# Skip term, normalisation and output products of a recurrent stage, placed anew between TensorE, VectorE and ScalarE

## The diff under test

The skip term D * xs is no longer two matmuls with a diagonal matrix that begin the accumulation of y. Two VectorE instructions in "gated" add it, from PSUM into a new tile yD, and the gate then reads yD; the y region of PSUM is free again after these two. Silu writes B and C into tiles of their own in two instructions of 64 partitions, and VectorE's copy of C goes away. VectorE's normalise of unit U + 1 in the even half becomes normalise of unit U + 2 in the odd half before, behind the statistics and ahead of the gate. On TensorE the output products ("output", with the sums of squares) come behind "carried" in both halves, and in the odd half behind the X1 projection as well.

```diff
@@ -1011,9 +1011,6 @@
         for hh in range(2):
             rows = slice(64 * hh, 64 * hh + 64)
             link(v.tensor_copy(mem.Dcol[rows, :, c], raw[rows, 2, :, 2 * c + hh]))
-    for l in range(L):
-        for c in range(2):
-            link(v.tensor_scalar(mem.diagD[:, l, c, :], mem.ident[:], mem.Dcol[:, l, c:c + 1], None, ALU.mult))
 
 
 RESET, NO_LIMIT = -30000.0, -1e30
@@ -1094,8 +1091,8 @@
     s = {n: mem.sem("m_" + n) for n in (
         "cw_in prep_step wx_ready bn merged var_ready rstd_ready xn_ready xT_mm xnT_sb xh_sb xl_sb conv_mm silu_sb dt_mm "
         "x4_ready ax_ready u_ready a_ready cu_mm cu_sb aT_mm high_sb low_sb blk_ready blkU_ready ab_mm scan_ready carry_mm g_mm "
-        "g21_sb e_ready xs_mm dtx_ready dtxw_ready M_ready M21_ready y_mm y2_ready sq_ready sum_ready so_mm ms_ready rs_ready "
-        "x_done ct_ready dt_step pads").split()}
+        "g21_sb e_ready xs_mm dtx_ready dtxw_ready M_ready M21_ready y_mm skip_ready y2_ready sq_ready sum_ready so_mm ms_ready rs_ready "
+        "x_done dt_step pads").split()}
 
     def unit_tiles(M):
         return 4 * (M % 4)
@@ -1146,8 +1143,8 @@
                                      m.blkA[:, half * 512:half * 512 + 512], start=True, stop=True)
                 last.then_inc(s["ab_mm"], 1)
                 wait(pe, s["M_ready"], g)
-                B, C = m.BC[0:64, M % 2, :], m.CT[:, M % 2, :]
-                pe.wait_ge(s["ct_ready"], M + 1)
+                B, C = m.B[:, M % 2, :], m.C[:, M % 2, :]
+                pe.wait_ge(s["silu_sb"], 5 * M + BC + 1)
                 t0, t1 = slice(p * 256, p * 256 + P), slice(p * 256 + P, p * 256 + 256)
                 for i, (rows, cols) in enumerate(((t0, t1), (t0, t0), (t1, t1))):
                     at_ = (256, 0, P)[i]
@@ -1235,18 +1232,15 @@
                 par, l = g % 2, M // 4
                 pe.wait_ge(s["M21_ready"], g + 1)
                 pe.wait_ge(s["dtxw_ready"], g + 1)
-                wait(pe, s["y2_ready"], g)
+                wait(pe, s["skip_ready"], 2 * g)
                 dtx, dtxw, Mx, M21 = m.dtx[:, par, :], m.dtxw[:, par, :], m.M[:, par, :], m.M21[:, par, :]
-                for c in range(2):
-                    pe.matmul(Yp[:, c * 256:c * 256 + 256], mem.diagD[:, l, c, :], m.xs[:, M % 2, c, p * 256:p * 256 + 256],
-                              start=(c == 0), stop=False)
                 for c in range(2):
                     for i in range(2):
                         for hh in range(2):
                             h = 2 * c + hh
                             pe.matmul(Yp[64 * hh:64 * hh + 64, c * 256 + i * P:c * 256 + i * P + P],
                                       dtx[:, i * 256 + h * 64:i * 256 + h * 64 + 64],
-                                      Mx[:, h * 256 + i * P:h * 256 + i * P + P], start=False, stop=False)
+                                      Mx[:, h * 256 + i * P:h * 256 + i * P + P], start=(c == 0 and i == 0), stop=False)
                     for hh in range(2):
                         h = 2 * c + hh
                         last = pe.matmul(Yp[64 * hh:64 * hh + 64, c * 256 + P:c * 256 + 256], dtxw[:, h * 64:h * 64 + 64],
@@ -1264,19 +1258,18 @@
                         conv(U, BC)
                     if p == 1 and exists(U):
                         conv(U, Z0)
-                    if g >= 1:
-                        if p == 1 and exists(U):
-                            pe.wait_ge(s["low_sb"], U + 1)
-                        output(g - 1)
+                        conv(U, X1)
+                        pe.wait_ge(s["low_sb"], U + 1)
                     if M >= 0:
                         carried(g, p)
+                    if g >= 1:
+                        output(g - 1)
                     if p == 0 and exists(U):
                         conv(U, X0)
                         decay_ends(U, g)
                     if p == 0 and exists(U + 1):
                         tokens_across(U + 1)
                     if p == 1 and exists(U):
-                        conv(U, X1)
                         conv(U, Z1)
                     if p == 1 and exists(U + 1):
                         steps_of(U + 1, g)
@@ -1301,8 +1294,12 @@
                     a.activation(m.gT[:, par, int(part == Z1), :], shared(part, U), ACT.Silu).then_inc(s["silu_sb"], 1)
                 else:
                     bias = at["conv_b"][:, (U // 4) * 3 + chunk(part):(U // 4) * 3 + chunk(part) + 1]
-                    out = m.BC[:, par, :] if part == BC else m.xs[:, par, chunk(part), :]
-                    a.activation(out, shared(part, U), ACT.Silu, bias=bias).then_inc(s["silu_sb"], 1)
+                    src = shared(part, U)
+                    if part == BC:
+                        a.activation(m.B[:, par, :], src[0:64, :], ACT.Silu, bias=bias[0:64, :])
+                        a.activation(m.C[:, par, :], src[64:P, :], ACT.Silu, bias=bias[64:P, :]).then_inc(s["silu_sb"], 1)
+                    else:
+                        a.activation(m.xs[:, par, chunk(part), :], src, ACT.Silu, bias=bias).then_inc(s["silu_sb"], 1)
 
             def tokens_out(U):
                 src, lnw, lnb = shared(XT, U), at["ln_w"][:, U // 4:U // 4 + 1], at["ln_b"][:, U // 4:U // 4 + 1]
@@ -1429,7 +1426,12 @@
                 v.wait_ge(s["y_mm"], g + 1)
                 v.wait_ge(s["silu_sb"], 5 * M + 5)
                 wait(v, s["so_mm"], g - 1)
-                v.tensor_tensor(blocks(m.y2[:, par, :], 2), blocks(Yp, 2), m.gT[:, M % 2, :, p * 256:p * 256 + 256],
+                for c in range(2):
+                    v.scalar_tensor_tensor(out=m.yD[:, c, :], in0=m.xs[:, M % 2, c, p * 256:p * 256 + 256],
+                                           scalar=mem.Dcol[:, M // 4, c:c + 1], in1=Yp[:, c * 256:c * 256 + 256],
+                                           op0=ALU.mult, op1=ALU.add).then_inc(s["skip_ready"], 1)
+                v.wait_ge(s["skip_ready"], 2 * g + 2)
+                v.tensor_tensor(blocks(m.y2[:, par, :], 2), m.yD[:], m.gT[:, M % 2, :, p * 256:p * 256 + 256],
                                 ALU.mult).then_inc(s["y2_ready"], 1)
 
             def normalise(U):
@@ -1457,8 +1459,6 @@
                         mean_square(g - 1)
                     if M >= 0:
                         weights(g)
-                    if p == 0 and exists(U + 1):
-                        normalise(U + 1)
                     if g >= 1:
                         residual(g - 1)
                     if p == 1 and exists(U + 2):
@@ -1466,9 +1466,8 @@
                     if p == 1 and exists(U + 1):
                         steps_in(U + 1)
                         tokens_low(U + 1)
-                    if p == 1 and exists(U):
-                        v.wait_ge(s["silu_sb"], 5 * U + 1)
-                        v.tensor_copy(m.CT[:, U % 2, :], m.BC[64:P, U % 2, :]).then_inc(s["ct_ready"], 1)
+                    if p == 1 and exists(U + 2):
+                        normalise(U + 2)
                     if M >= 0:
                         gated(g, M, p)
             mean_square(PAIRS - 1)
@@ -1712,7 +1711,7 @@
         m.cw = mem.sb("m_cw", [P, 4, 384])
         m.Wh, m.Wl = mem.sb("m_Wh", [P, 2, 4, 384], F32R), mem.sb("m_Wl", [P, 2, 4, 384], F32R)
         m.Wzh, m.Wzl = mem.sb("m_Wzh", [P, 2, 256], F32R), mem.sb("m_Wzl", [P, 2, 256], F32R)
-        m.xs, m.BC, m.CT = mem.sb("m_xs", [P, 2, 2, 512]), mem.sb("m_BC", [P, 2, 512]), mem.sb("m_CT", [64, 2, 512])
+        m.xs, m.B, m.C = mem.sb("m_xs", [P, 2, 2, 512]), mem.sb("m_B", [64, 2, 512]), mem.sb("m_C", [64, 2, 512])
         m.gT = mem.sb("m_gT", [P, 2, 2, 512])
         m.x4, m.ax, m.eu, m.poly = (mem.sb("m_" + n, [P, 16]) for n in ("x4", "ax", "eu", "poly"))
         m.sp = mem.sb("m_sp", [P, 2, 16])
@@ -1720,6 +1719,7 @@
         m.M, m.M21, m.G21 = mem.sb("m_M", [P, 2, 1024]), mem.sb("m_M21", [P, 2, 512]), mem.sb("m_G21", [P, P])
         m.dtx, m.dtxw = mem.sb("m_dtx", [P, 2, 512]), mem.sb("m_dtxw", [P, 2, 256])
         m.y2, m.sq = mem.sb("m_y2", [P, 2, 512]), mem.sb("m_sq", [P, 2, 512])
+        m.yD = mem.sb("m_yD", [P, 2, 256])
         m.sum = mem.sb("m_sum", [P, 2, 256])
         m.ms, m.rs = mem.sb("m_ms", [P, 2]), mem.sb("m_rs", [P, 2])
         mamba(nc, mem, xm, at, t["L1_attn_conv_w"])
```

More of the change, by code:

```diff
@@ L1588, in program @@
         mem.ones, mem.zeros = mem.sb("ones", [P, 2]), mem.sb("zeros", [P, 2, 3])
-        mem.Dcol, mem.diagD = mem.sb("Dcol", [P, 4, 2]), mem.sb("diagD", [P, 4, 2, P])
+        mem.Dcol = mem.sb("Dcol", [P, 4, 2])
         mem.rows_of, mem.picked = mem.sb("rows_of", [P, 12]), mem.sb("picked", [P, 4])
```

## What the kernel has to compute

```
xn = layernorm(x) * w + b
zxbcdt = xn @ in_w                      # z 256, xBC 384, dt 4 columns
dt = softplus(zxbcdt[..., -4:] + dt_bias)
xBC = silu(conv_b + sum(pad(xBC)[:, k:k + L, :] * conv_w[k] for k in range(4)))
xs, B, C = xBC[..., :256] (4 heads of 64), xBC[..., 256:320], xBC[..., 320:]
h_t = h_{t-1} * exp(dt_t * A) + dt_t * xs_t * B_t ;  y_t = h_t . C_t
y = y + D * xs                          # the skip term
y = y * silu(z)
y = y * rsqrt(mean(y * y) + 1e-5) * norm_w
x = x + y @ out_w
```

## Baseline

| | before |
|---|---|
| median of 3 executions | 1261.98 us (1257.09 to 1262.55) |
| profiled execution, its own time | 1262.82 us |
| its span in the profile | 1261.1 us |
| TensorE matmul busy | 1138.9 us (90%) |
| VectorE busy | 779.9 us (62%) |
| ScalarE busy | 617.8 us (49%) |
| GpSimd busy | 426.6 us (34%) |
| first and last start of the scan on VectorE (32 of them) | 611.1 and 980.4 us |

### Profiler output for the unedited kernel

How to read it: one execution, slowest core, us unless ns; L and a number is a source line. 1 busy time by engine, 2 the same in 40 slices (tenths; PEclk the granted TensorE clock), 3 DMA queues, 4 the chain that set the end, 5 groups by cost and what they waited for, 6 DMA issues and landing times. The chain is left out here.

```text
span 1261.1 us, 22750 instructions
## 1 busy us (share of the span) xinstructions
PE 1138.9 (90%) x8114; PEld 952.0 (75%) x8114; DVE 779.9 (62%) x2361; ACT 617.8 (49%) x1207; POOL 426.6 (34%) x475
## 2 busy tenths in 40 slices
PE   4899999995799999993899999999999459999996
PEld 3677777774799999982688888788887349999996
DVE  3577777773265645444588788788777436566634
ACT  2577777772243535331556556555555024444542
POOL 1355555553141411105354354364243225111101
PEclk9699999999799999995899999999999659999999
DMA  3200000001210000001000000000000112000000
GB/s 81 66 1 0 0 0 0 0 1 34 59 43 1 2 1 1 1 1 50 1 2 26 1 1 26 1 1 1 1 1 1 34 42 60 2 9 1 10 1 17
DMA packets 23626, 18.37 MB, mean 15 GB/s; under 512 B 3400, under 2 KB 22384, under 8 KB 23536
## 3 DMA queue, kind: packets, MB, share of 16 engines
q1 hardware_dynamic: 23536, 17.19, 4.6%
HBM read 16.13 MB, written 1.05 MB: 14 GB/s over the span
## 5 line engine op out<-in xcount | busy, mean ns | idle before, releaser
L625 DVE SCALAR_TENSOR_TENSOR tokens_a<-ps,gates,tokens_a 128x128 f32<-128x128 f32 x512 | 144.2, 345 | 211.9 <-PE ps L521 209.0
L313 POOL TENSOR_TENSOR probs<-probs,rden 128x1024 f32<-128x1024 f32 x64 | 121.1, 1893 | 146.2 <-DVE rden L291 146.2
L418 POOL TENSOR_TENSOR norm<-norm,neg_half 128x4 f32<-128x4 f32 x36 | 36.6, 1016 | 361.5 <-DVE norm L414 361.5
L551 ACT ACTIVATE tokens_b<-ps,cols 128x512 f32<-128x512 f32 x128 | 81.0, 683 | 125.3 <-PE ps L513 125.3
L551 ACT ACTIVATE f_hidden<-ps,cols 128x512 f32<-128x512 f32 x128 | 80.9, 683 | 101.4 <-PE ps L513 101.4
L521 PEld LDWEIGHTS ps<-f_W,f_hidden 128*128 128x128 f32 x1024 | 124.1, 192 | 5.2
L521 PEld LDWEIGHTS ps<-e_W,tokens_b 128*128 128x128 f32 x1024 | 124.0, 192 | 5.0
L242 ACT ACTIVATE probs<-ps,nm 128x256 f32<-128x256 f32 x256 | 118.1, 481 | 13.3 <-DVE nm L285 13.3
L521 PE MATMUL ps<-e_W,tokens_b 128*128 128x128 f32 x1024 | 124.4, 275 | 0.0
L521 PE MATMUL ps<-f_W,f_hidden 128*128 128x128 f32 x1024 | 124.4, 275 | 0.0
L235 ACT COPY probsT<-ps 128x1024 f32<-128x1024 f32 x64 | 64.8, 1013 | 70.7 <-PE ps L207 70.6
(11 more groups left out here) (230 smaller groups left out, 2692.0 us busy)
## 6 DMA issues: line engine op xcount, KB each, us to landing
e_W<-in_L_ffn_w_dram SPq DMA_DIRECT2D x32, 128.0 KB, 2.3
f_W<-in_L_ffn_w_dram SPq DMA_DIRECT2D x32, 128.0 KB, 2.4
m_cw<-in_L_attn_conv_w_dram SPq DMA_DIRECT2D x4, 768.0 KB, 4.1
in_all<-in_L_attn_in_w_dram SPq DMA_DIRECT2D x1, 1288.0 KB, 7.0
x_all<-in_L_attn_X_dram SPq DMA_DIRECT2D x4, 256.0 KB, 3.7
out_dram<-x_all SPq DMA_DIRECT2D x4, 256.0 KB, 2.3
Wq<-in_L_attn_Wq_dram SPq DMA_DIRECT2D x1, 512.0 KB, 5.3
Wpost<-in_L_attn_Wpost_dram SPq DMA_DIRECT2D x4, 128.0 KB, 5.3
```

The costliest lines, as they stand in the source:

```text
L313: g.tensor_tensor(slot, slot, rden[:, j1 % 4, :].rearrange("p (w o) -> p w o", o=1).broadcast_to([P, W, 256]), ALU.mult).then_inc(s["n_rea ...
L551: last = a.activation(self.mem.hidden[:, k % 2, h, :], self.H[:, k % 2, h, :], self.func, bias=self.bias_of(n, h))
L625: last = v.scalar_tensor_tensor(out=acc[:, t, :], in0=self.Y[:, j % 2, t * P:(t + 1) * P], scalar=self.gates(of)[:, t, gate:gate + 1], in1 ...
```

## A guess before measuring

VectorE's lengthened chain was to bound the recurrent stage, with TensorE waiting (TensorE alone as limit: about 40 us gained). A mean loss of 1.1 us in about 15.5 units gave 17 us: 1279 us, 1250 to 1297 in 8 of 10 cases.

## Measured

Change in run time: +2.2%.

The changed kernel takes 1288.45 us (median of 4; 1287.81 to 1290.92), against 1262.11 us for the kernel before on the same chip: a ratio of 1.0218, 95% interval 1.0203 to 1.0232. The profiled execution took 1287.81 us, its span is 1286.1 us. So the change makes the kernel 26 us slower.

A forecast was written before the change was run, and what follows sets the result against it.

The forecast's parts named there:

- a mean loss of 1.1 us: Recurrent stage: each of about 15.5 units was to lose 1.1 us on average, giving 17 us.
- The saving on TensorE: Recurrent stage: skip matmuls gone, 1.9 us a unit; transposes no longer waiting for normalised tokens, some 0.7 us a unit.
- The slip of the weights by 2.7 us: Odd half, VectorE: output products behind X1 delay the mean square, so the weights behind it start 2.7 us later.
- The gate at 1.65 us: VectorE's gate: grows from 0.69 us to about 1.65, by two passes over PSUM of 256 columns, then the product.
- Normalise at 1.3 us, or 2.1 us beside the weight preparation: Odd half, VectorE: normalise newly behind the token work, 1.3 us, or 2.1 beside GpSimd's weight preparation.
- TensorE's saving turning into a wait at "carried": Recurrent stage, TensorE: it waits at "carried" for the late scan, and its saving turns into that wait.
- The forecast's own sums: Even half: scan starts near 714.4 to 715.3, not 710.48; gate would start at 723.8 to 724.7 instead of 723.10.
- The way to the other side: Odd half's slip smaller, VectorE's pieces overlapping closer, TensorE's shorter program sets the period; half its saving gives 1242 us.

## Review

### Why the prediction held, and where it missed

The forecast was 17 us more, 1279 us. The changed kernel takes 1288.45 us, 26.3 us more than the kernel before. The direction and the mechanism came out; three sizes did not.

**The main cause.** VectorE takes the mean square of the half before ahead of the weights, in a fixed order. The change put TensorE's output products, which the mean square needs, behind the X1 projection in the odd half; VectorE then stood idle 2.2 us in each steady odd half of the trace, and 39.6 us over the stage, for an instruction of 0.16 us, and everything behind it slipped. Three runs show it. The kernel before with nothing but TensorE's new order took 1283.27 us against 1261.35 us, 21.9 us more. The changed kernel with nothing but VectorE's order adapted in the odd half (mean square behind the weights, residual behind the statistics) took 1248.97 us, 39 us less than the changed kernel and below the kernel before. With nothing but the output products moved back ahead of X1 in the odd half, the changed kernel took 1263.49 us, 25 us less.

**Where it was lost.** The forecast spread a mean loss of 1.1 us over all units. In the trace, from the scan of one odd half to that of the next, an ordinary unit loses 0.5 us (23.6 to 24.0 us), and one whose normalise lies beside GpSimd's weight preparation (its three instructions that get projection weights ready) loses 3.1 us (24.4 to 27.5 us, six units). In these six the late output products meet two more things, the slow normalise and the lower clock, that are told below. With the output products moved back alone, TensorE's wait for the scan in such a unit fell from 3.2 to 2.1 us, and the lower clock followed one of the six waits in place of all six.

**The saving on TensorE** was said to be 1.9 us a unit for the skip matmuls, plus 0.7 us a unit for the transposes' wait. The matmuls are gone and the steady wait for normalised tokens too; but this wait was 5.4 us over the whole steady stretch, so about 0.35 us a unit, half of what was said. It consisted of five waits of 0.65 us and one of 2.15 us, and the other units had none.

**The slip of the weights by 2.7 us** was right in mechanism and too large: from the start of the scan to the weights it took 3.42 us before and takes 5.18 us after, so 1.76 us more. With TensorE's order changed alone it took 6.05 us, so 2.63 us more, as forecast. The 0.87 us between the two is about what the gate grew by, which starts the scan later against TensorE's program; that this is the reason is argued, not shown.

**The gate at 1.65 us** measured 1.59 us (701.11 to 702.70: two instructions of skip term, 0.87 us, then 0.69 us).

**Normalise at 1.3 us, or 2.1 us beside the weight preparation** measured 1.12 us and 2.94 us, so a term that was too small by 0.84 us in six units, 5 us in all. The 2.1 us had been read in the even half, where normalise began 0.89 us after GpSimd's first instruction (717.00 and 717.89); in the odd half it begins with it, as both come right behind the root that GpSimd works out.

**TensorE's saving turning into a wait at "carried"**, the matmul that needs the scan, came out: 31.2 us, from 0.0. What the sum put at nothing is the clock. After a wait of 3.23 us TensorE worked at the lower level for some time, and a stretch of 2.04 us took 3.65 us. The even halves with such a stretch last 13.0 to 13.1 us from scan to scan, the ordinary ones 11.46 us; seven of them make 11 us, half of the 22.7 us. The granted clock says the same: it lacks 0.19 x 50 = 9.5 us of full speed from 660 to 960 us, where six of the seven lie. A loss as such needs no lower clock, as with TensorE's order changed alone it stayed at 1.00 and the kernel took 1283.27 us.

**How near the number came is in part luck.** A slip too large by 0.9 us in every unit stood against a normalise too small in six units and a clock that was left out, and the stage got 22.7 us longer where 17 us were forecast. The parts do not add up exactly either way. The forecast's own sums are a little off as well: its parts put the even scan at 714.25 to 715.05 us, not 714.4 to 715.3, and from the latter the gate would start at 723.6 to 724.5 us, not 723.8 to 724.7.

**The way to the other side** was named as a smaller slip in the odd half, by which TensorE's shorter program would set the period, with 1242 us. The slip was smaller, but not small enough. With VectorE's order adapted there is no slip, TensorE waits at "carried" in the steady units only beside the weight preparation (five times 1.25 us and once 1.75), and 1248.97 us is near that figure.

**Interaction.** With the output products late, the skip term on VectorE and normalise in the odd half each lie on the chain that sets the period: undone alone, they gave back 8.5 and 9 us (1279.95 and 1279.30 us). Part of that is the clock, which was 1.00 from 660 to 960 us with the skip term undone. Which of them pays once VectorE's order is adapted was not run, nor was the writing of C by Silu by itself.

### What to carry to other kernels

When a producer is moved later in one engine's program, look up where the consumer stands in the other engine's program, and what stands behind it there: a tiny instruction (0.16 us here) that waits in order holds all that follows. Move the consumer in the same change; here that, with the residual moved too, turned 26 us lost into 14 us gained. And read the price of an instruction in the place where it is going: what runs beside it on the other engines sets it, and a mean over all places hides that (normalise: 1.12 and 2.94 us).

### What was not expected of the hardware

**A wait of TensorE can cost more than its length.** After 3.23 us without a matmul the output products took 2.05 us, not 1.14, and full pace was back at 748.02, 4 us after the wait's end: the lower of the two levels, 1.2 GHz in place of 2.4 (granted clock 0.57 from 744 to 748 us). Such a stretch followed each of the six waits of 3.2 us in the changed kernel. But the length of the wait alone does not decide: it followed one of seven waits of 1.4 us as well, and one of six waits of 2.1 us in the run with the output products back. The one behind a short wait, on TensorE:

```profile
797.19 0.50 PE L1180 MATMUL ps<-m_blkU,select 128*128 128x512 f32 x1 [1.41 <-DVE m_M L1348]
...
800.02 0.63 PE L1197 MATMUL ps<-m_xh,m_Wh 128*128 128x512 f32 x1
```

A matmul of this form takes 0.40 us elsewhere; the granted clock was 0.50 from 799 to 802 us. After the wait of 1.42 us at 718.17 it stayed at 1.00.

**VectorE's normalise beside GpSimd.** Single instructions of normalise (128x128, all operands in SBUF) took 0.34 us in the median and up to 1.18 us. The long ones stand beside these, GpSimd's timeline of the changed kernel:

```profile
736.29 1.01 POOL L1546 TENSOR_TENSOR m_rstd<-m_veps,neg_half 128x4 f32<-128x4 f32 x1 [2.95 <-DVE m_veps L1413]
737.26 1.01 POOL L1488 TENSOR_TENSOR m_cw<-m_cw,in_all 128x384 f32<-128x384 f32 x1
738.33 0.51 POOL L1489 CAST m_Wh<-m_cw 128x384 fp32r<-128x384 f32 x1
738.92 1.01 POOL L1490 TENSOR_TENSOR m_Wl<-m_cw,m_Wh 128x384 fp32r<-128x384 f32 x1
```

VectorE's four began at 737.33 and lasted 2.94 us, until 740.27, and GpSimd's three ended at 739.93: the four took about as long as GpSimd was at work. Taken singly, the first three of them end 0.08 us behind the end of one of GpSimd's three each, and the fourth takes 0.34 us. The Trainium skill, "SBUF — State Buffer", section "Who interferes with whom", states that VectorE and GpSimd share a pair of SBUF ports, that an instruction of the `tensor_scalar` kind can take both, and that the one that comes second is blocked for the whole of the other's instruction. The trace agrees: the excess of the longest, 1.18 - 0.34 = 0.84 us, fits into one instruction of GpSimd of 1.01 us. No run here took the weight preparation away to show it by itself.
